# The final stage of a two-layer graph network, worked off in half blocks inside the gather stage's loop

### Which function is being tuned?

```python
x = _layernorm(x + _L0_gnn_ref(x, src, dst, edge_weight, ...))
x = _layernorm(x + _L1_gnn_ref(x, node_vec1, src, dst, edge_attr_4, edge_attr_64, ...))
```

```python
h = SILU_NORM * silu(edge_scalars @ (W_fc1 / 8.0))
weight = h @ (W_fc2 / 8.0)                       # four 32-wide weights of an edge
sc0, sc1 = fctp_scalar(x0, x1, node_attr, W_sc0, W_sc1, MUL)
f0, f1 = fctp_scalar(x0, x1, node_attr, W_l1_0, W_l1_1, MUL)
g0, g1 = f0[edge_src], f1[edge_src]              # the gather
mA, mB, mC, mD = (segment sums over edge_dst of products of weight, g and edge_attr) / 4
c0 = (mA @ W_l2_A0 + mB @ W_l2_B0) * s
c1 = (mC with W_l2_C1 + mD with W_l2_D1) * s
angle = 0.1 * (mA @ W_l3_A + mB @ W_l3_B) * s
return cos(angle) * merge_irreps(sc0, sc1) + sin(angle) * merge_irreps(c0, c1)
```

### What does the change do?

It works on half blocks (HB = 256 nodes, HC = 2 columns a partition, NHB = 49, so one half block for each turn of four groups), inside the gather stage's loop:

- Final stage and its tiles are gone. DVE copies 256 nodes of both parts of `table` into `staged` at position 0 of turn hb+2; PE transposes it at position 2 (the angle with it, from one partition); DVE takes both out of PSUM (`from_sums`) and reduces the angle (`angle`, 11 instructions, each behind the one before) at position 3. In the next turn ACT takes Sin at 0, DVE does `combined` at 1, ACT the root at 2, DVE `normalised` at 3; in the turn after that ACT scales at 0 and stores at 1. `xs_scratch` is loaded by ACT's queue at 2.
- The transposed values lie in PSUM behind `ps_c[0]`, so PE waits for some steps of DVE there (`g_lin`, `e_add`).
- The steps go on to NSG + 16, and 20 instead of 4 are written out ahead of the loop.
- A half block must not be staged before its last edge has been added. The prologue now tests that on `base0`: if npass is above 1, or a half group of groups 4h+2 to 4h+5 begins below node 256 h, `nsum_i` is npass + 1, else npass. The gather stage runs `nsum_i` times, each with the final work in it; the last pass writes what counts.
- The prologue gets `attr_h` for that: one memset on POOL, two loads on SP, two transposes on PE, one copy on DVE.

```diff
+                    dve.tensor_scalar(more[:, 0:1], tot[:, 2:3], 1.5, None, ALU.is_gt)
+                    link(dve.tensor_scalar(floor[:, :], iota_f[0:1, 0:NHB - 1], float(HB), None, ALU.mult))
+                    dve.tensor_tensor(under[:, 4:NH - 4].rearrange("o (h c) -> o h c", c=2 * UN),
+                                      base0[0:1, 4:NH - 4].rearrange("o (h c) -> o h c", c=2 * UN),
+                                      floor[:, :, None].to_broadcast([1, NHB - 1, 2 * UN]), ALU.is_lt)
+                    link(dve.tensor_scalar(under[:, NH - 4:NH], base0[0:1, NH - 4:NH], float((NHB - 1) * HB), None, ALU.is_lt))
+                    link(dve.tensor_reduce(more[:, 1:2], under[:, 4:NH], AX.X, ALU.max))
+                    link(dve.tensor_tensor(more[:, 2:3], more[:, 0:1], more[:, 1:2], ALU.max))
+                    link(dve.tensor_tensor(more[:, 3:4], tot[:, 2:3], more[:, 2:3], ALU.add))
+                    dve.tensor_copy(nsum_i[:, :], more[:, 3:4])
...
-            npass = nc.values_load(npass_i[0:1, 0:1], min_val=1, max_val=N // W + 1)
+            npass = nc.values_load(nsum_i[0:1, 0:1], min_val=1, max_val=N // W + 2)
...
+                            if j == 2 and live_self(q - 2):
+                                done(pe, g_stage, q - 2)
+                                done(pe, e_add, m if live_sg(m) else NSG + i, 2)
+                                done(pe, g_lin, q - 2, 1)
+                                for c in range(HC):
+                                    pe.transpose(ps_lin[:, c, :], staged[:, 0, c:HB:HC], ident[:, :])
+                                for c in range(HC):
+                                    last = pe.transpose(ps_ang[:, c:c + 1], staged[0:1, 1, c:HB:HC], ident[0:1, 0:1])
+                                last.then_inc(g_tr, 1)
...
-                        sweep(act, body, 0, NSG + 1, 4, 192)
+                            if j == 0 and live_self(q - 4):
+                                hb = q - 4
+                                done(act, g_nb, hb)
+                                uses(act, g_out, hb, 16)
+                                for c in range(HC):
+                                    last = act.activation(o_sb[:, c, :], y[:, c, :], ACT.Identity,
+                                                          bias=nb[:, c:c + 1], scale=rs[:, c:c + 1])
+                                last.then_inc(g_o, 1)
+                            if j == 0 and live_self(q - 3):
+                                done(act, g_arg, q - 3)
+                                done(act, g_t, q - 3, 1)
+                                act.activation(trig[:, :, :], r1[:, :, :], ACT.Sin).then_inc(g_trig, 1)
...
+                            if j == 2 and live_self(q - 2):
+                                done(act, g_t, q - 2, 1)
+                                act.dma_start(xs_in[:, :, :, :].rearrange("p c g d -> p (c g d)"),
+                                              half_rows(xs_d, q - 2, NP)).then_inc(g_xs, 16)
+                            if j == 2 and live_self(q - 3):
+                                done(act, g_var, q - 3)
+                                done(act, g_rs, q - 3, 1)
+                                act.activation(sd[:, :], var[:, :], ACT.Sqrt).then_inc(g_sd, 1)
+                        sweep(act, body, 0, END, FIRST, 192)
+                        act.wait_ge(g_out, 16 * NHB)
...
                                 done(dve, e_lin, m)
+                                if j == 3 and live_self(q - 2):
+                                    from_sums(q - 2)
                                 done(dve, e_add, m, 1)
...
+                            if j == 0 and live_self(q - 2):
+                                done(dve, e_add, m if live_sg(m) else NSG - 1)
+                                done(dve, g_tr, q - 2, 1)
+                                dve.tensor_copy(staged[:, :, :], table[:, :, bass.ds((q - 2) * HB, HB)]).then_inc(g_stage, 1)
+                            if j == 3 and live_self(q - 2):
+                                angle(q - 2)
+                            if j == 1 and live_self(q - 3):
+                                combined(q - 3)
+                            if j == 3 and live_self(q - 3):
+                                normalised(q - 3)
+                        sweep(dve, body, 0, END, FIRST, 192)
```

More of the change, by code:

```diff
@@ L128, in graph_layers @@
         npass_i = sb("npass_i", [1, 1], I32)
+        nsum_i = sb("nsum_i", [1, 1], I32)
         iota_f = sb("iota_f", [P, P])
@@ L167, in graph_layers @@
             attr_r = tmp("attr_r", [NB, NP, CB])
+            attr_rh = tmp("attr_rh", [NHB, NP, HC])
+            floor = tmp("floor", [1, NHB - 1])
+            under = tmp("under", [1, NH])
+            more = tmp("more", [1, 4])
             ext = tmp("ext", [98, 2, 4])
@@ new lines, in graph_layers @@
+            ps_lin = ps_cb[0][:, 4 * W:4 * W + HB].rearrange("p (c d) -> p c d", c=HC)
+            ps_ang = ps_cb[0][:, 4 * W + HB:4 * W + HB + HC]
+            assert HB == HC * D
+            staged = tmp("staged", [P, 2, HB])
+            lin = tmp("lin_g", [NP, HC, D])
+            xs_in = tmp("xs_in", [NP, HC, 2, D])
+            t_sb = tmp("t_sb", [NP, HC, D])
+            y = tmp("y_g", [NP, HC, D])
+            o_sb = tmp("o_sb", [NP, HC, D])
+            th = tmp("th", [NP, HC])
+            k2 = tmp("k2", [NP, HC])
@@ new lines, in graph_layers @@
+            over = tmp("over", [NP, HC])
+            r1 = tmp("r1", [NP, 2, HC])
+            trig = tmp("trig", [NP, 2, HC])
+            sin_a = tmp("sin_a", [NP, HC])
+            st6 = tmp("st6_g", [NP, HC, 6])
+            mv = tmp("mv_g", [NP, HC, 2])
+            var = tmp("var_g", [NP, HC])
+            sd = tmp("sd_g", [NP, HC])
+            r0 = tmp("r0_g", [NP, HC])
+            nw = tmp("nw_g", [NP, 2, HC])
+            rs = tmp("rs_g", [NP, HC])
+            nb = tmp("nb_g", [NP, HC])
@@ L963, in graph_layers, with half_rows, half_used @@
+            ANGLE = 11
+            def half_rows(t, hb, n):
+                return t[bass.ds(hb * HB, n * HC), :].rearrange("(p c) d -> p (c d)", c=HC)
+            def half_used(hb):
+                return HLAST if isinstance(hb, int) and hb == NHB - 1 else NP
+            FIRST, END = 20, NSG + 16
             with nc.Block() as block:
@@ L1061, in _, with from_sums @@
+                        sweep(act, body, 0, END, FIRST, 192)
+                        act.wait_ge(g_out, 16 * NHB)
                     @block.vector
                     def _(dve):
+                        def from_sums(hb):
+                            done(dve, g_tr, hb)
+                            done(dve, g_y, hb, 1)
+                            dve.tensor_copy(lin[:, :, :], ps_lin[:, :, :])
+                            done(dve, g_trig, hb, 1)
+                            dve.tensor_scalar(th[:, :], ps_ang[:, :], 0.1, None, ALU.mult).then_inc(g_lin, 1)
@@ new lines, in normalised @@
+                        def normalised(hb):
+                            done(dve, g_sd, hb)
+                            dve.reciprocal(r0[:, :], sd[:, :]).then_inc(g_rs, 1)
+                            done(dve, g_rs, hb)
+                            refine(dve, var[:, :], r0[:, :], nw, rs[:, :], g_nw, hb)
+                            dve.scalar_tensor_tensor(out=nb[:, :], in0=mv[:, :, 0], scalar=-1.0,
+                                                     in1=rs[:, :], op0=ALU.mult, op1=ALU.mult).then_inc(g_nb, 1)
```

263 lines of the change are left out of this document (93 added, 170 removed).

### What does the profiler show before the change?

How to read it: one execution, slowest core, us unless ns; L and a number is a source line. 1 busy time by engine, 2 the same in 40 slices (tenths; PEclk the granted TensorE clock), 3 DMA queues, 4 the chain that set the end, 5 groups by cost and what they waited for, 6 DMA issues and landing times. The chain is left out here.

```text
span 5431.3 us, 83511 instructions
## 1 busy us (share of the span) xinstructions
PE 3483.9 (64%) x18421; PEld 2898.9 (53%) x18421; DVE 2695.4 (50%) x11176; ACT 2614.4 (48%) x9201; POOL 4079.9 (75%) x3277
## 2 busy tenths in 40 slices
PE   3555555555555555555555377888888888888872
PEld 2334433333334334333433256888888888878871
DVE  4556555555655565555555383333333333333338
ACT  1222223222222222222222166888888888888863
POOL 1888888888888888888888756777777777777750
PEclk9666767676776777676667587777777777777775
DMA  7666666666666666666666783222323323332323
GB/s 258 111 112 112 112 113 112 112 117 115 113 110 116 112 112 113 112 112 111 114 112 105 136 228 106 79 81 79 81 79 82 80 81 81 79 81 80 81 72 128
DMA packets 698443, 588.07 MB, mean 108 GB/s; under 512 B 286734, under 2 KB 566184, under 8 KB 695325
## 3 DMA queue, kind: packets, MB, share of 16 engines
q0 software_dynamic: 286576, 224.93, 28.7%
q1 hardware_dynamic: 396280, 310.47, 20.1%
q10 hardware_dynamic: 15542, 52.19, 2.4%
HBM read 374.64 MB, written 212.60 MB: 108 GB/s over the span
## 5 line engine op out<-in xcount | busy, mean ns | idle before, releaser
L709 POOL DMA_INDIRECT sums_scratch<-vals,to_i x1568 | 2455.6, 1566 | 592.5 <-issue 434.8
L996 POOL DMA_INDIRECT fg<-f_scratch,src_e x1568 | 1490.2, 950 | 499.7 <-issue 477.6
L617 PE MATMUL ps_n<-same,hot 128*40 128x128 f32 x3136 | 695.8, 415 | 1363.2 <-issue 1363.2
L1049 ACT ACTIVATE hot<-raw,e_s 128x40 f32<-128x40 f32 x6272 | 1392.2, 313 | 348.8 <-DVE raw L1072 320.6
L617 PEld LDWEIGHTS ps_n<-same,hot 128*40 128x40 f32 x3136 | 557.8, 185 | 1472.4 <-issue 1408.3
L660 ACT COPY near<-ps_n 40x512 f32<-40x512 f32 x196 | 113.3, 578 | 1684.9 <-PE ps_n L617 1684.9
L1025 PE MATMUL ps_eu<-hot,prod 128*128 128x120 f32 x3136 | 888.4, 377 | 0.0
L1023 PEld LDWEIGHTS ps_eu<-hot,prod 128*128 128x128 f32 x3136 | 623.0, 244 | 309.5 <-DVE prod L1079 264.8
L1078 DVE TENSOR_TENSOR prod<-ps_ew,fg 128x256 f32<-128x256 f32 x392 | 164.6, 420 | 1242.9 <-DMA fg<-f_scratch,src_e 1242.9
L1023 PE MATMUL ps_eu<-hot,prod 128*128 128x40 f32 x3136 | 618.9, 288 | 251.6 <-DVE prod L1079 251.1
L1025 PEld LDWEIGHTS ps_eu<-hot,prod 128*128 128x128 f32 x3136 | 618.8, 245 | 0.0
(11 more groups left out here) (189 smaller groups left out, 3716.1 us busy)
## 6 DMA issues: line engine op xcount, KB each, us to landing
srow_s<-in_src SPq DMA_DIRECT2D x196, 512.0 KB, 3.5
e_s<-in_edge_attr SPq DMA_DIRECT2D x196, 256.0 KB, 3.8
hid_scratch<-hid SPq DMA_DIRECT2D x196, 256.0 KB, 3.7
hid_e<-hid_scratch SPq DMA_DIRECT2D x196, 256.0 KB
sums_scratch<-zeros ACTq DMA_DIRECT2D x24, 1056.0 KB, 20.8
sums_scratch<-vals,to_i POOLq DMA_INDIRECT x1568
fg<-f_scratch,src_e POOLq DMA_INDIRECT x1568
t_in<-sums_scratch POOLq DMA_DIRECT2D x72, 256.0 KB, 7.8
```

Source lines behind the costliest of these rows:

```text
L617: last = pe.matmul(ps_n[t // TH][:, t % TH, :], hot[:, k, t, :], same[:, k, t, :], start=True, stop=True)
L709: pool.indirect_dma_start(out=sums_d[i], out_offset=bass.IndirectOffsetOnAxis(ap=to_i[:, j, t:t + 1], axis=0), in_=vals[:, j, t, :], in_of ...
L996: pool.indirect_dma_start(out=fg[:, j, t, :], out_offset=None, in_=f_d, in_offset=bass.IndirectOffsetOnAxis(ap=src_s[:, j, t:t + 1], axis= ...
L1049: last = act.activation(hot[:, k, t, c, :], raw[:, k, t, :], ACT.Copy, scale=e4_s[:, j, t, c:c + 1])
```

### How long did it take before?

| what | us |
|---|---|
| median of 3 runs (5432.44 to 5437.48) | 5435.71 |
| the profiled execution's own time | 5433.08 |
| its span, first to last instruction | 5431.3 |
| PE busy | 3483.9 |
| DVE busy | 2695.4 |
| ACT busy | 2614.4 |
| POOL busy | 4079.9 |

### What was expected?

POOL's gather issue was taken to bound the gather stage. Profiled 5433.1, less 119.3 (151.3 final stage removed, 32 tail kept), plus 0.3 prologue and 3 slower gathers, gives 5317; with 2.6 to the median, 5320 us, range 5303 to 5355.

### Faster or slower?

Faster: a run takes 2.1% less time than it did.

| | before | changed |
|---|---|---|
| median, us | 5435.08 (5432.44 to 5437.48) | 5321.28 (5316.66 to 5323.96) |
| profiled execution, time and span, us | 5433.08, 5431.3 | 5320.57, 5319.1 |
| first gather to last gather, starts | 3295.86 to 5262.77: 1966.91 | 3296.62 to 5275.23: 1978.61 |
| last gather's start to the end of the span | 168.5 | 43.9 |

The ratio is 0.979, 95% interval 0.978 to 0.9801, over 8 runs of each: 113.8 us less. The two spans differ by 112.2, and the last two rows of the table say where that lies: everything ahead of the gathers +0.8, the gathers +11.7, what follows the last one -124.6. The +0.8 is within scatter: in the profiled executions of this document the first gather starts anywhere from 3293.9 to 3303.0 us, and from 3294.8 to 3301.8 in those whose code ahead of the gathers is that of the kernel before.

A forecast was written before the change was run, and what follows sets the result against it.

The forecast's parts named there:

- ahead of the gathers: Prologue: one memset on POOL before ACT's first DMA adds 0.3 us (0 to 1); the other added instructions cost nothing.
- profiled execution to median: Whole kernel: the median of the runs lies 2.6 us above the profiled execution.
- POOL slowed by DVE: Gather stage: DVE's added work lengthens POOL's gathers, at most 0.06 in 1.9 us of it; 3 us taken, 0 to 8.
- The tail: Behind the last group's addition: the last half blocks' final work and the end of the span take 32 us (25 to 45).
- ACT's room: Gather loop: ACT idles 6.9 us a turn, added work takes 4.1 and issues up to 1.0; 1.8 to 2.8 remain.
- It closes within the turn: Gather loop: ACT, made up to 3.9 us late by DVE's late raws, waits again at position 0; no loss.
- Rival 1: ACT in the gather loop: table loads cost more than their length, 1 us a turn, +50 us, 5370; 8 in 100.
- Rival 2: Gather loop: DVE's SBUF-to-SBUF copies and tensor_scalars hold POOL for their whole length, +35 us, 5355; 6 in 100.
- Rival 3: Gather loop: PE stays at its lower clock and becomes the bound, +364 us, 5684; 3 in 100.
- Rival 4: Gather stage: the added pass over the edges runs after all, some 1,990 us more, 7310; 1 in 100.

The follow-up runs named there:

- before_raw_late: The kernel before, with two bn_stats of 128 elements on DVE ahead of rel at every position, so raw comes later: 5449.47 us, ratio 1.0027.
- after_raw_first: The changed kernel, with staging, angle, combined and normalised moved on DVE from a body's end to behind the next body's raw: 5313.7 us, ratio 0.9775.
- after_best: As after_tuned (after_raw_first's order, three fillers), but with the staging copy where the changed kernel has it: 5305.1 us, ratio 0.9763.
- The doses: ACT copies of 128 elements added behind position 0's scalings: changed kernel with 16, 5390.91 us, with 32, 5582.5 us; after_best with 16, 5312.77 us.
- wide_copy: The kernel before, with an SBUF-to-SBUF tensor_copy of 1,200 elements a partition on DVE behind raw at every position: ratio 1.0148.
- after_tuned: after_raw_first with one filler bn_stats on DVE ahead of rel at position 0 and two in combined: 5310.72 us, ratio 0.9771.
- wide_tt: The kernel before, with a tensor_tensor of two SBUF inputs, 640 elements a partition each, on DVE behind raw at every position: ratio 1.0133.

### Why the prediction came out as it did

The forecast was 5320, the median 5321.28. Two terms were mis-sized in opposite directions, by +8.7 and -5.3 us, and cancelled; that the total came within 2 us is luck. By the profiled execution:

| term of the sum | forecast | measured |
|---|---|---|
| gathers slowed by DVE | +3 (0 to 8) | +11.7 |
| last gather's start to the end | 49.2 | 43.9 |
| ahead of the gathers | +0.3 | +0.8 |
| profiled execution to median | +2.6 | +0.7 |

- *POOL slowed by DVE* is the step that failed: the size lay outside its own bounds. It took the price from the earlier trace rows, two indirect DMAs of another loop, and multiplied 0.06 us by DVE's added work. The price is not per busy time but per coincidence: for a raw up to 0.32 us or nothing, by where in a gather it starts. It also left out that the old raw is such an operation and that the new work moves it. *before_raw_late* shows that a shift alone costs 15 us, *after_raw_first* that the order on DVE takes back 8, *after_best* that order, three fillers and the copy in its old place together take back 16. The first rows that could have told stood in the trace before: a raw at 4184.68 beside a gather of 1.18 us.
- *The tail*, 32 us behind the last addition, was 25.5, near the lower end of 25. From that addition to the end of the last store's issue it took 20.6 us, not 22.7; from there to the end 4.9, not the 6.6 + 1.2; the 1 us for a late ACT wasn't there. The last gather's start to that addition took 1.2 us more than before.
- *ACT's room.* Added work of 4.1 us was forecast, and idling fell by 3.4, leaving 3.5 a turn, not 1.8 to 2.8. "It closes within the turn" held. The doses put a number on the rest: 2.0 us of it could be used at a dose of 3.3 us, 1.3 at one of 6.5. For a step that takes more, the order on DVE has to change first.
- *Rival 1, drains at table loads.* Refuted: 0.02 us ahead of the load and 0.01 behind, twice a turn, and 69 loads in 1,400 us with 1.2 us of idling ahead of them in all. The Trainium skill, ScalarE: Activation LUTs, "What ACT_TABLE_LOAD costs", has 1.28 us for the load, which the rows agree with, and a drain of 1.38 us, which no row here has.
- *Rival 2, copies hold POOL.* Its mechanism is real (*wide_copy*, +78 us), its size here was nothing: the staging copy started 0.7 to 0.9 us into its gather in 33 turns from 3600 to 5000 us and 0.6 us in one, where it costs nothing. Moved to 1.0 to 1.2 us, in *after_raw_first* and *after_tuned*, it costs 0.13 us a turn. The argument against it from the earlier trace rows was good for the TENSOR_SCALARs shown there and not for copies.
- *Rival 3, PE's clock.* Refuted: 0.78 granted in the stage, where it was 0.77, so about the same mix of its two levels.
- *Rival 4, a second pass.* Refuted: 1568 gathers in the whole page.

What stays open: why a copy that starts 0.4 us into a gather delays it while an addition doesn't; a copy started 0.6 to 0.7 us in (25 staging copies of *after_best*, 3600 to 5000 us) leaves the gather alone and takes 0.53 us itself on average instead of 0.42. Open too is what makes the TENSOR_SCALARs of L559 hold and those of L564 not: they differ in length and in operands. That *after_tuned*'s median lies 5 us over its profiled execution fits the early start of that execution (first gather 6.0 us ahead of *after_best*'s): the medians of the two differ by 5.6 us and their stages by 6.1. The other executions have no trace, so it isn't shown.

### What carries over to other kernels?

When work is moved under an engine that bounds a stage, ask not only whether it fits but what it shifts: here the added instructions themselves cost POOL 3 us, and the old raw behind them, pushed over the start of a gather, cost 8.6. Put what others wait for first and the deferred work behind it: that order gave 8 us, with three fillers and the copy left in its place 16, and then at least 1.3 us a turn more of room on ACT. Idle time in front of an engine is room only so far as what it waits for does not itself wait for that engine: measure it with a dose.

### What did the runs show of the hardware?

- A gather by indirect DMA of 128 rows takes POOL 0.94 us and comes every 1.25. If it starts while DVE is in an operation with two SBUF inputs, or in a copy from SBUF to SBUF, it is longer by what is left of that operation less 0.13 us (up to 0.65, *wide_tt*). If the operation, a raw, began 0.044 us or less ahead of the gather, the gather keeps its 0.94 us and the raw takes 0.52 to 0.57 us instead of 0.49 (46 cases). An addition that starts 0.4 to 0.5 us into the gather costs nothing, a copy there 0.40. A reduction of the same length costs nothing.
- Scatters by indirect DMA (1.545 us, first edge loop) are held by TENSOR_SCALARs over 128 elements (0.155 us with 0.25 to 0.30 us left), not by those over 40 elements, and not by an operation with one input in PSUM (148 cases).
- DVE, which waits for POOL's gathers, runs at a nearly fixed phase to them: such coincidences come in most turns or in hardly any (raw of position 0 before 41 of 48, of position 2 in the changed kernel 44 of 49, before 0 of 49).
- A table load between two activations takes 1.28 us from 0.02 us behind the one to 0.01 us ahead of the other.
